# Eleven sparse token tiles instead of ten in a two-layer attention and mixture-of-experts kernel

**Profiler page.** The page is one execution under the profiler, slowest core; times in us unless marked ns, Lnnn a source line. Parts: engine busy times, 40 slices in busy tenths (PEclk is TensorE's granted clock), DMA queues, the critical chain, the costliest instruction groups (busy, mean ns, idle before and its releaser), DMA issues.

```text
span 713.1 us, 12740 instructions
## 1 busy us (share of the span) xinstructions
PE 662.3 (93%) x4092; PEld 379.5 (53%) x4092; DVE 462.1 (65%) x1335; ACT 469.2 (66%) x665; POOL 226.7 (32%) x374
## 2 busy tenths in 40 slices
PE   5858899999999999799978999999999999999998
PEld 3512222222222222498665666669999975555554
DVE  7778867543846778467553676666565655666764
ACT  4759999899999999477541444446777753333332
POOL 1740000000000000000057777704434327777740
PEclk9969999999999999999999999999999999999999
DMA  8999910000000000001035899986777747999873
GB/s 238 380 310 277 355 67 1 1 1 1 2 1 1 1 1 0 1 2 60 1 96 168 236 300 278 282 261 191 217 227 222 228 150 203 202 203 206 206 189 104
DMA packets 81720, 104.68 MB, mean 147 GB/s; under 512 B 28982, under 2 KB 45654, under 8 KB 81654
## 3 DMA queue, kind: packets, MB, share of 16 engines
q1 hardware_dynamic: 76534, 93.36, 45.9%
q0 software_dynamic: 5120, 10.50, 5.6%
HBM read 70.83 MB, written 43.48 MB: 160 GB/s over the span
## 4 chain that ended last, share of the span: by engine, by line
PE 72%; DVE 14%; ACT 8%; issue 4%; DVEq 2%; POOL 0%; POOLq 0%; ACTq 0%
PE PS L1868 15%; PE PS L1862 14%; PE PS L1511 7%; ACT E L615 6%; PE PS L1919 5%; PE PS L1909 5%; PE PS L1497 3%; PE PS L1900 3%; PE PS L1789 3%; PE PS L1648 2%; PE PS L1560 2%; PE PS L1463 2%; PE PS L1638 1%; PE PS L1774 1%; DVE qy L884 1%
## 5 line engine op out<-in xcount | busy, mean ns | idle before, releaser
L615 ACT ACTIVATE E<-PS 128x1536 f32<-128x1536 f32 x171 | 233.8, 1522 | 13.6 <-PE PS L1497 13.1
L774 ACT ACTIVATE SI<-PS 128x384 f32<-128x384 f32 x160 | 78.4, 490 | 129.1 <-PE PS L1862 116.5
L1511 PE MATMUL PS<-E,VS 128*32 128x512 f32 x1024 | 135.8, 610 | 2.5 <-ACT E L615 1.3
L1315 DVE TENSOR_TENSOR HM<-SI,CWB 128x384 f32<-128x384 f32 x160 | 88.7, 557 | 67.7 <-ACT SI L774 66.4
L1868 PE MATMUL PS<-HM,W 128*128 128x384 f32 x320 | 129.9, 490 | 2.5 <-DVE HM L1315 2.5
L1862 PE MATMUL PS<-XT,W 128*128 128x384 f32 x320 | 129.4, 489 | 0.0
L527 POOL DMA_INDIRECT expert_inputs<-XN,rows_i x80 | 79.9, 998 | 57.2 <-DVE rows_i L1267 33.1
L1868 PEld LDWEIGHTS PS<-HM,W 128*128 128x128 f32 x320 | 61.0, 192 | 44.7 <-issue 3.7
L1497 PE MATMUL PS<-QT,KT 32*128 32x512 f16 x512 | 66.8, 388 | 11.9 <-ACT E L615 10.5
L1497 PEld LDWEIGHTS PS<-QT,KT 32*128 32x128 f16 x512 | 16.5, 91 | 113.6 <-ACT E L615 98.2
L1862 PEld LDWEIGHTS PS<-XT,W 128*128 128x128 f32 x320 | 58.1, 191 | 32.8 <-ACT SI L774 0.3
(11 more groups left out here) (296 smaller groups left out, 962.7 us busy)
## 6 DMA issues: line engine op xcount, KB each, us to landing
CWB<-combine_weights SPq DMA_DIRECT2D x160, 192.0 KB, 4.1
expert_inputs<-zeros SPq DMA_DIRECT2D x8, 1280.0 KB, 14.6
w_raw<-expert_weights SPq DMA_DIRECT2D x40, 256.0 KB, 4.7
Hn<-expert_inputs SPq DMA_DIRECT2D x40, 256.0 KB, 3.7
expert_outputs<-w_raw SPq DMA_DIRECT2D x40, 256.0 KB, 3.9
expert_weights<-in_L_ffn_w_gate_dram SPq DMA_DIRECT2D x4, 1280.0 KB, 9.2
expert_weights<-in_L_ffn_w_down_dram SPq DMA_DIRECT2D x8, 640.0 KB, 8.3
expert_outputs<-zeros SPq DMA_DIRECT2D x1, 5120.0 KB, 17.6
```

The lines of the kernel that those rows point to most:

```text
L615: nc.scalar.activation(E[:, g % RING, 0:w, :], PS[:, 3 * (g % 2):3 * (g % 2) + w, :], ACT.Exp, scale=SCALE0).then_inc(S["exp_act"], 1)
L774: nc.scalar.activation(SI[:, g % 2, :], gate_bank(g)[:, 0:DW], ACT.Silu).then_inc(S["s_act"], 1)
L1315: TT(HM[:, g % 4, :], SI[:, g % 2, :], CWB[:, w % 4, DW * c:DW * c + DW], ALU.mult)\
L1511: last = MM(PS[32 * c:32 * c + 32, 6, :], VS[:, s, k, c, :], E[:, u // 3 % RING, u % 3, :], start=(k == 0), stop=(k == NB - 1), skip_group ...
```

**Starting point.**

| what | value |
|---|---|
| median of 3 runs | 717.89 us |
| profiled execution: own time, span | 715.01 us, 713.1 us |
| granted TensorE clock, mean | 0.983 |
| TensorE (PE) busy | 662.3 us, 93% |
| VectorE (DVE), ScalarE (ACT) busy | 462.1 us (65%), 469.2 us (66%) |
| GpSimd (POOL) busy | 226.7 us, 32% |
| first dense stage starts (first product of L1868 in the chain) | at 392.3 us |
| busy from 420 to 480 us: PE, POOL, DMA share | 60.00 of 60.00 us, 34.47 us, 0.93 |
| busy from 580 to 640 us: PE, POOL, DMA share | 60.00 of 60.00 us, 42.05 us, 0.87 |
| busy from 680 to 700 us: PE, POOL, DMA share | 20.00 of 20.00 us, 5.99 us, 0.68 |

**Task.**

```python
# L1 attention: k = softmax over the tokens; context = k^T v; out = (q context) w_out + b_out + x
# L1 experts, on the same normalised x (T = 2048 tokens):
probs = sigmoid(x @ router_w.T + expert_bias)
top_w, top_idx = top_k(probs, 8)
top_w = 2.5 * top_w / (sum(top_w) + 1e-9)
combine = zeros((T, 160)).at[arange(T)[:, None], top_idx].set(top_w)
h1 = silu(einsum('th,eih->eti', x, w_gate))          # 64 inner channels an expert
routed = einsum('eti,ehi->th', h1 * combine.T[:, :, None], w_down)
shared = silu(x @ w_gate_shared.T) @ w_down_shared.T
```

**Patch.**

- Tiles 0 to 10 are sparse (eleven), tiles 11 to 15 dense (five), in chunks of 384 and 256 columns. The slots become 88 + 80 = 168 tiles, 42 batches.
- The first dense stage takes 38 of the 80 pairs instead of 30, the second 42 instead of 50.
- The middle stage routes tiles in order 0 to 15, ranks the sparse tiles before the second half of the attention's q, k and v, and computes the slot numbers before the second k_max. The first group of scattered tiles has four tiles, the second seven.
- Sparse tiles 0 to 5 are added during the second dense stage (one each ten chunks, from its 17th), 6 to 10 after the dense result; each of those is stored alone.

```diff
-    NS = 10
+    NS = 11
-    DW = 384
-    DC = ND * P // DW
+    DTILES = [3, 2]
+    DC = len(DTILES)
+    DW = P * DTILES[0]
+    DCW = ND * P
-    NP1 = 30
+    NP1 = 38
+    FIRST = 4
+    WK1 = 46
...
# GpSimd
             for t in range(NS):
-                if t % NRS == 0:
-                    pool.wait_ge(S["rows_dve"], t // NRS + 1)
+                if t in (0, FIRST):
+                    pool.wait_ge(S["rows_dve"], 2 if t else 1)
...
# VectorE, middle stage
-            choose_slots(0)
-            choose_slots(1)
+            for r in range(NR):
+                choose_slots(r)
             k_max(0)
-            choose_slots(2)
-            choose_slots(3)
-            choose_slots(4)
+            first_slots()
+            rows(0)
             choose(0)
             k_max(1)
-            first_slots()
-            rows(0)
+            choose(1)
+            choose(2)
...
# VectorE, second dense stage and end
-                t, k = (g - G1 - 12) // 8, (g - G1 - 12) % 8
-                if g >= G1 + 12 and t < NS and k < TOPK // 2:
+                t, k = (g - G1 - 17) // 10, (g - G1 - 17) % 10
+                if g >= G1 + 17 and t < 6 and k < TOPK // 2:
                     add_routed(t, 2 * k)
...
+            for t in range(6, NS):
+                for k in range(TOPK // 2):
+                    add_routed(t, 2 * k)
...
# TensorE, middle stage
-            route(3)
-            route(4)
+            route(0)
+            route(1)
             pe.wait_ge(S["x1_dve"], NT)
             pe.wait_ge(S["h1_act"], 2)
             k_T(0)
             pe.wait_ge(S["xT_act"], NG - 1)
             q_T(0, 2)
+            route(2)
+            rank(0)
             pe.wait_ge(S["h1_act"], NG - 1)
             q_T(1, 3)
+            route(3)
+            rank(1)
             v_tiles(0)
-            route(0)
+            route(4)
+            rank(2)
+            route(5)
             x_T(NG - 1)
-            route(5)
-            rank(0)
+            rank(3)
             v_tiles(1)
+            rank(4)
             route(6)
-            rank(1)
+            rank(5)
+            route(7)
...
```

More of the change, by code:

```diff
@@ L54, in two_block_layer_kernel @@
     TOPK = 8
-    NS = 10
+    NS = 11
     ND = NT - NS
[L57 to L60, removed]
-    DW = 384
-    DC = ND * P // DW
+    NR = -(-NS // 2)
+    DENSE = [[t for t in range(max(NS, 2 * r), 2 * r + 2)] for r in range(NS // 2, NT // 2)]
+    NRD = len(DENSE)
+    DTILES = [3, 2]
+    DC = len(DTILES)
+    DW = P * DTILES[0]
+    DCW = ND * P
     NTL = NS * TOPK + NP
@@ L184, in two_block_layer_kernel @@
         XT = sb("XT", [P, T], F32, ph1)
-        PRS = sb("PRS", [P, NS, NE], F32, ph1)
+        PRS = sb("PRS", [P, 2 * NR, NE], F32, ph1)
         KEY = sb("KEY", [P, NS, NE], F32, ph1)
@@ L189, in two_block_layer_kernel @@
         less = sb("less", [P, NE], F32, ph1)
-        CWB = sb("CWB", [P, 4, DC * DW], F32, ph1)
+        CWB = sb("CWB", [P, 4, DCW], F32, ph1)
         SI = sb("SI", [P, 2, DW], F32, ph1)
         HM = sb("HM", [P, 4, DW], F32, ph1)
-        MT = sb("MT", [P, DC * DW], F32, ph1)
+        MT = sb("MT", [P, DCW], F32, ph1)
         even_to = sb("even_to", [P, NTL], F32, ph1)
@@ L231, in two_block_layer_kernel @@
         V1 = mid(T).rearrange("p (t n) -> p t n", t=NT)
-        prd = mid(3 * 2 * NE).rearrange("p (r t e) -> p r t e", r=3, t=2)
+        prd = mid((NT - 2 * NR) * NE).rearrange("p (t e) -> p t e", e=NE)
         rest = mid(2 * NE).rearrange("p (t e) -> p t e", t=2)
-        cw = mid(3 * 2 * NE).rearrange("p (r t e) -> p r t e", r=3, t=2)
+        cw = mid(ND * NE).rearrange("p (t e) -> p t e", e=NE)
         hmask = mid(P)
@@ L239, in two_block_layer_kernel @@
         SHS = mid(2 * CH).rearrange("p (c n) -> p c n", c=2)
-        CWT = mid(2 * DC * DW).rearrange("p (a n) -> p a n", a=2)
+        CWT = mid(2 * DCW).rearrange("p (a n) -> p a n", a=2)
         chosen = mid(NS * NE // 2).bitcast(BF16).rearrange("p (t e) -> p t e", t=NS)
@@ L245, in two_block_layer_kernel @@
         xsT = HT[:, 0:T // 2].rearrange("p (s n) -> p s n", s=2)
-        WGb = XT[:, T - 2 * QB * P:T].rearrange("p (s n) -> p s n", s=2)
+        WGb = XT[:, 0:2 * QB * P].rearrange("p (s n) -> p s n", s=2)
         Yb = w_raw[:, :, :, :, :].rearrange("p s a b n -> p s (a b n)")
@@ L267, in two_block_layer_kernel @@
         ld_x = [S[f"ld_x{g}"] for g in range(NG)]
-        cw_dram = nc.dram_tensor("combine_weights", [NE, DC * DW], F32).ap()
+        cw_dram = nc.dram_tensor("combine_weights", [NE, DCW], F32).ap()
         rows_all = (NTL + NS * TOPK) * P
@@ L286, in logits, with pair, chunk @@
             return bank(4 + i % 2)[:, 0:2 * NE].rearrange("p (t e) -> p t e", t=2)
+        def pair(r):
+            return range(2 * r, min(2 * r + 2, NS))
+        def chunk(g):
+            c = g % DC
+            return c, P * sum(DTILES[:c]), P * DTILES[c]
         def evicted_by(n):
@@ L376, in _ @@
             sp.wait_ge(S["zeros_pool"], 1)
-            for n in range(0, NBT, 5):
-                sp.dma_start(xs_v[:, n:n + 5, :, :].rearrange("q b j d -> q b (j d)"),
-                             zeros[:, :].unsqueeze(1).broadcast_to([P, 5, QB * D])).then_inc(S["xs_zero"], 16)
+            for n in range(0, NBT, 7):
+                sp.dma_start(xs_v[:, n:n + 7, :, :].rearrange("q b j d -> q b (j d)"),
+                             zeros[:, :].unsqueeze(1).broadcast_to([P, 7, QB * D])).then_inc(S["xs_zero"], 16)
             for j in range(0, NP, 20):
@@ L393, in load_combine @@
                     row = cw_dram[2 * w + e:2 * w + e + 1, :]
-                    sp.dma_start(CWB[INTER * e:INTER * e + INTER, w % 4, :], row.broadcast_to([INTER, DC * DW]))\
+                    sp.dma_start(CWB[INTER * e:INTER * e + INTER, w % 4, :], row.broadcast_to([INTER, DCW]))\
                       .then_inc(S[f"cwl{w % 4}"], 16)
@@ L447, in _, with store_sparse, store_dense @@
                 combine_after(g)
-            for t in range(TS0, NT, 2):
-                sp.wait_ge(S["add_dve"], t - TS0 + 2)
-                sp.dma_start(out_t[:, t:t + 2, :], X[:, t:t + 2, :]).then_inc(S["stored"], 16)
+            def store_sparse(t, n):
+                sp.wait_ge(S["add_dve"], t + n)
+                sp.dma_start(out_t[:, t:t + n, :], X[:, t:t + n, :]).then_inc(S["stored"], 16)
+            def store_dense(c):
+                t = NS + sum(DTILES[:c])
+                sp.wait_ge(S["fo_dve"], c + 1)
+                sp.dma_start(out_t[:, t:t + DTILES[c], :], X[:, t:t + DTILES[c], :]).then_inc(S["stored"], 16)
+            for t in range(0, 6, 2):
+                store_sparse(t, 2)
             for c in range(DC):
[L452 to L455, removed]
+                store_dense(c)
+            for t in range(6, NS):
+                store_sparse(t, 1)
+            sp.wait_ge(S["stored"], 16 * (3 + DC + NS - 6))
         @block.gpsimd
@@ L520, in _ @@
             last.then_inc(S["hmask_pool"], 1)
-            pool.wait_ge(S["xs_zero"], 16 * (NBT // 5))
+            pool.wait_ge(S["xs_zero"], 16 * (NBT // 7))
             for t in range(NS):
-                if t % NRS == 0:
-                    pool.wait_ge(S["rows_dve"], t // NRS + 1)
+                if t in (0, FIRST):
+                    pool.wait_ge(S["rows_dve"], 2 if t else 1)
                 for k in range(TOPK):
@@ L528, in _ @@
                         out=xs_dram, out_offset=bass.IndirectOffsetOnAxis(ap=rows_i[:, t, k:k + 1], axis=0),
-                        in_=XN[:, TS0 + t, :], in_offset=None).then_inc(S["scattered"], 16)
+                        in_=XN[:, t, :], in_offset=None).then_inc(S["scattered"], 16)
             regs = [pool.alloc_register(f"stage{i}") for i in range(2 * QB)]
@@ L546, in _ @@
             for s in range(4):
-                pool.wait_ge(S[f"yst{s}"], 16 * (NBT // 4))
+                pool.wait_ge(S[f"yst{s}"], 16 * len(range(s, NBT, 4)))
             pool.wait_ge(S["res_dve"], 1)
@@ L660, in probabilities @@
             def probabilities(r):
[L661 to L664, removed]
+                act.wait_ge(S["rt_pe"], r + 1)
+                dst = PRS[:, 2 * r:2 * r + 2, :] if r < NR else prd[:, 2 * (r - NR):2 * (r - NR) + 2, :]
+                nc.scalar.activation(dst, logits(r), ACT.Sigmoid).then_inc(S["pr_act"], 1)
             act.wait_ge(S["ld_l1"], 16 * 9)
-            act.wait_ge(S["xs_zero"], 16 * (NBT // 5))
+            act.wait_ge(S["xs_zero"], 16 * (NBT // 7))
             act.wait_ge(S["y_zero"], 16)
@@ L685, in ranks, with by_expert @@
                 act.wait_ge(S["rank_pe"], r + 1)
-                if r == NRS - 1:
+                if r == NR - 1:
                     copy(less[:, :], bank(7)[:, 2 * NE:3 * NE]).then_inc(S["less_act"], 1)
-                copy(KEY[:, 2 * r:2 * r + 2, :], bank(7)[:, 0:2 * NE].rearrange("p (t e) -> p t e", t=2))\
+                n = len(pair(r))
+                copy(KEY[:, 2 * r:2 * r + n, :], bank(7)[:, 0:n * NE].rearrange("p (t e) -> p t e", t=n))\
```

(190 more changed lines are left out.)

**Effect.** The kernel now needs 0.82% more time.

The changed kernel takes 723.46 us (median of 5 runs), the kernel before 717.45 us (5 runs): a ratio of 1.0082, 95% interval 1.0061 to 1.0104. It is slower by some 6 us. Its profiled execution took 723.46 us with a span of 721.7 us, against 715.01 and 713.1 before.

The account below looks back on a forecast made before the run. GpSimd's gathers bound the kernel: last landing 710.1, adds 3.5 and store 2.6 give 716.2 us, 3.1 over the old span; with 0.5 for the middle stage, 717.9 + 3.6 = 721.5 us, 8 in 10 between 715.5 and 726.5.

Parts of the forecast that it names:

- The gain of the second dense stage does not reach the end: Second dense stage on TensorE: falls from 129.5 to 90.7 us, but the 38.8 us are lost because GpSimd becomes the limit.
- Each gather at 1.285 us: GpSimd's row of gathers: 88 instead of 80, one each 1.285 us, with only issue gaps between them.
- The scatters done before the slot loads: GpSimd's 88 scatters, also 1.285 us each: they begin earlier in the new order and should finish before the slot loads.
- The first dense stage, forecast 4.4 us longer: First dense stage on TensorE: 38 pairs at 2.16 us instead of 30 at 2.59, so 82.1 us instead of 77.7.
- Eight more slot tiles at 0.58 us, 4.6 us: Slot products on TensorE: eight more tiles at 0.58 us each delay the gathers by 4.6 us.
- 0.5 us on the middle stage: Middle stage: seven-tile second slot-number group and one more rank on TensorE, against two fewer transposes, shift everything by 0.5 us.
- The landing of the last gather, 4.3 us: End of GpSimd's row: the last gather starts at 705.8 us and its data lands 4.3 us later, at 710.1.
- The other side, 715.5 us by an earlier dense stage: Rival: fewer TensorE waits on ScalarE's evictions start the dense stage and GpSimd chain some 6 us earlier; faster given 0.18.

**Why the prediction was right.**

The forecast was 721.5 us, slower by 3.6 us, because the row of gathers on GpSimd would become the limit. Measured were 723.46 us, slower by 6 us. The reason held, and the path was the one forecast; but the gathers began 6.7 us later than forecast (601.2 instead of 594.5 us), of which 2.3 us are scatter in layer 0 and 4.4 us terms in front of them that were put too small. The landing of the last gather was put 1.8 us too long. That these errors partly cancel is luck.

**The gain of the second dense stage does not reach the end: right, and the main cause.** The stage's 42 pairs at two widths were to take 90.7 us instead of 129.5, a gain of 38.8 us. From the last slot product to the last dense product it takes 89.7 us instead of 128.2, 38.5 us less, and the last dense product starts at 685.8 us instead of 708.2. But GpSimd issues 88 gathers in one row, and its last one starts at 713.3 us. With eight of them left out the kernel took 711.79 us; with 40 left out it took 691.8 us and TensorE ended it again. That run's layer 0 was 2.5 us shorter, so the gathers hold the kernel some 29 us behind what the other engines need. With 34 instead of 38 pairs in the first dense stage, and all else the same, it took 713.57 us, 9.9 us less and below the 717.45 of before: what made this change a loss is that eight and not four more pairs stand before the slots, in front of a row that cannot start until the slots are done.

**Each gather at 1.285 us: right.** 1.288 us were measured over the row, with nothing but 0.3 us issue gaps between them.

**The scatters done before the slot loads: right.** The last of the 88 starts at 472.2 us, the first slot load is issued at 485.0 us.

**The first dense stage, forecast 4.4 us longer: 6.2 us.** From the first weighted product to the first slot product it takes 101.8 us instead of 95.6. The products had the forecast pace (0.65 and 0.43 us in the chain), as this stretch of the changed kernel's chain of waits shows:

```profile
404.19 0.65 PE PS L1893 x2
404.84 0.43 PE PS L1900 x2
...
408.94 0.45 PE PS L1818 x4
...
409.41 0.70 DVE W L1328
...
410.25 1.06 PE PS L1909 x8
```

By the loop, 57 down and 56 gate products of 0.648 us (73.2 us) stand before the first slot transposes of the kernel before; in the changed one there are 73 wide and 72 narrow ones, 73 x 0.648 + 72 x 0.432 = 78.4 us. That is 5.2 us; the three down products behind these transposes take 0.4 us less. The forecast's sum by whole pairs, 4.4 us, also let the four gate products ahead of this stretch shrink. The trace has TensorE busy for 5.1 us more in the stretch and idle for 1.1 us more. The last lines above show most of the idle time: a new wait of 0.9 us at the slot table (L1909), which now comes before VectorE has copied a block of expert weights.

**Eight more slot tiles at 0.58 us, 4.6 us: 5.7 us.** The 168 slot products' starts lie 97.8 us apart, 0.586 us a tile instead of 0.579. The extra 1.1 us lie within the scatter: the four experiments, with the same 168 slot products, have 96.1, 97.1, 97.7 and 98.5 us.

**0.5 us on the middle stage: too little, about 1.9 us.** The dense stage's first weighted product comes 4.2 us later, of which 2.3 us are already there at the end of layer 0, which ended between 328.2 and 330.7 us in the six traces of this code, and belong to no change. Of the rest, 0.8 us are the second group of slot numbers with seven tiles; these two rows of VectorE's timeline of the changed kernel show its dearest steps (start us, us):

```profile
391.18 1.32 DVE L1277 TENSOR_TENSOR KEY<-KEY,first 128x1120 f32<-128x1120 f32 x1
392.57 1.68 DVE L1281 MAX8 sel<-KEY 128x8 f32<-128x160 f32 x7
```

Before, with five tiles, they took 0.98 and 1.23 us. The remaining 1.2 us lie ahead of the first dense product: from the end of layer 0 to there TensorE is idle for 5.8 us instead of 4.8 and busy for 54.0 instead of 53.8. In the changed kernel the chain of waits runs there through the second k products, which end at 358.6 us instead of 350.6, their maximum (L1241) and exponential (L726), to the combine weights' transposes:

```profile
356.90 1.73 PE PS L1756 x4
...
358.66 1.24 DVE kmax L1241
...
359.92 1.22 ACT W L726 x2
...
361.18 0.67 PE PS L1774 x4
...
365.70 0.33 PE PS L1749
```

That the late k products cost the 1.2 us is not shown: with the attention's products put back ahead of the ranks, and VectorE's steps with them, the kernel took 727.0 us, because the slot numbers and the combine weights behind them came later. Nor is it the whole balance: the kernel before lost 1.5 us here, its second 16 context products (k^T v) taking 3.47 us at a granted clock of 0.54 (364.5 to 368.2 us), and the changed kernel, at 1.00, 1.95.

**The landing of the last gather, 4.3 us: 2.5 us.** 4.3 was the median of before, beside dense products and their loads. In the changed kernel gathers land 3.5 to 4.1 us after their start up to 684 us, and 2.4 to 2.5 us after it from there on, with TensorE done; the last one's add starts at 715.76 us, its gather at 713.28. The Trainium skill, Perfetto Trace Analysis, section "DMA Instruction — SWDGE (GPSIMD)", says that the profiler's end of such an instruction is the end of descriptor generation, not of the data movement. The trace agrees: the last gather's record ends 0.94 us after its start, the add starts 2.5 us after that start.

**The other side, 715.5 us by an earlier dense stage: did not come.** The dense stage was to start some 6 us earlier; its first product began 3.5 us later, 1.2 us counted from the end of layer 0.

From layer 0's end the stages add up: 1.9 + 6.2 + 5.7 us before the gathers, 0.1 more wait for them, and from the first gather to the end of the span 120.5 us instead of 128.1: 1.9 + 6.2 + 5.7 + 0.1 - 7.6 = 6.3 us.

**What to carry to other kernels.**

When a change takes work from the engine that sets the end, first lay the other engines' rows beside it: before, GpSimd's last gather started 26.6 us ahead of the end of the span, and the changed kernel needs 8.4 us behind its last one (landing, adds and store), so of the 38.5 us saved beside the gathers only some 18 could count. Eight more gathers took 10.6 of these and the row's later start 16.2, which is 8.6 us too much: the span grew by 8.6. Work that hides a serial row belongs behind the row's start, not in front of it: with four pairs moved back from the first to the second dense stage the same kernel went from 723.46 to 713.57 us.

**What the runs showed of the hardware.**

The pace at which GpSimd issues the gathers hardly depends on what else runs. Beside dense products and a DMA share of 0.66 to 0.77 they start every 1.28 us on average (601.2 to 684.5 us), most records taking 0.95 us and single ones up to 1.35; the last eleven, with TensorE idle, start every 1.25 us (700.78 to 713.28 us). Their landing does depend on it: 3.5 to 4.1 us beside the dense products, 2.4 to 2.5 us behind them. The windows view of the changed kernel (window, its length, busy us of PE, PEld, DVE, ACT, POOL with counts, granted clock, DMA share, GB/s):

```profile
660.00:680.00 20.00, 20.00 (x76) 14.14 (x75) 14.21 (x35) 8.12 (x20) 15.43 (x16) 1.00 0.66 202
680.00:700.00 20.00, 6.98 (x29) 4.57 (x27) 12.19 (x32) 2.38 (x6) 15.12 (x17) 0.75 0.33 95
700.00:721.70 21.70, 0.00 (x0) 0.00 (x0) 5.62 (x16) 0.00 (x0) 10.87 (x12) 0.50 0.17 47
```

The granted clock falls to 0.50, 1.2 GHz, once TensorE has run out of work, so the mean clock of the changed kernel (0.961 against 0.983) is a result of the idle end, not a cause of the longer time: the row that ends last is GpSimd's, and it went no slower.
